# Edge scores of a graph attention block: scatter three tiles behind the row transfers instead of five

## The chip, the cores and the metric

The kernel runs on one core of a Trainium2 chip. The metric is the device time of one execution in microseconds (us). The engines are named as in the profile: PE (TensorE), DVE (VectorE), ACT (ScalarE), POOL (GpSimd) and SP (SyncE). POOL and SP issue DMA transfers.

## The reference

The program is a chain of eight blocks on 625 nodes of width 768 with 20000 edges. The change touches the first of them alone, a graph attention block of two layers (8 heads, then 1 head). What its layers compute, cut from the reference:

```python
fs = (x @ Ws + bs).reshape(-1, H, D)
fd = (x @ Wd + bd).reshape(-1, H, D)
e = jax.nn.leaky_relu(fs[src] + fd[dst], 0.2)
logits = jnp.einsum('ehd,hd->eh', e, attn)
m = jax.ops.segment_max(logits, dst, num_segments=N)
ex = jnp.exp(logits - m[dst])
denom = jax.ops.segment_sum(ex, dst, num_segments=N)
alpha = ex / denom[dst]
out = jax.ops.segment_sum(alpha[:, :, None] * fs[src], dst, num_segments=N)
...
x = x + _L0_gnn_ref(_layernorm(x, axis=-1), src, dst, ...)
x = x + _L0_ffn_ref(_layernorm(x, axis=-1)[None], ...)[0]
```

The 20000 edges are padded to 160 tiles of 128 edges. The lines that matter here are the second pair: for each edge a row of `fs` and a row of `fd` are fetched, added, passed through the leaky ReLU and weighed into one logit per head.

## The kernel before

Each of the two layers has an edge-scoring stage, the function `edge_scores` (line 632). It is one block of instructions per engine, and it ends when every engine has ended. The stage with 8 heads is called the first stage here, the one with 1 head the second.

**The chain of a tile.** For tile n, POOL issues two indirect DMAs (`gather`, lines 694 to 699): 128 rows of `from_dram` into slot n mod 8 of `source_rows`, 128 rows of `to_dram` into the same slot of `target_rows` (776 or 769 numbers a row). DVE waits until both have landed, adds them (line 732), weighs the sum (line 742 or 744) and, with 8 heads, reduces it (line 750). The score of the tile is finished by a small add (line 756, in `finish`), which DVE makes only behind the adding and weighing of the next tile, except for the last of each eight tiles. Then POOL scatters the 128 scores by an indirect DMA into a grid in DRAM with one cell for each pair of nodes (`scatter`, lines 701 to 708). The scatter waits for the tile's score, and for the landing of the scatter before it that wrote the same grid: in the first stage there is one grid, in the second there are two in turn.

**The order on POOL** is written out by hand. In turn n POOL issues the gather of tile n and then the scatter of tile n - `LAG`; the last `LAG` turns have a scatter alone. POOL works in order, so a scatter whose score isn't there holds the gathers behind it. The same wait is what keeps a gather from writing into a slot that DVE still reads.

**What else runs in the stages.** ACT, DVE (`from_hot`, line 738) and PE build a count of the edges between each pair of nodes (lines 738, 803, 806, 829 to 832). At tile 80 DVE stops scoring, takes the finished counts out of PSUM (`save_counts`) and works on them: in the first stage by lines 774, 775 and, eight tiles later, 779; in the second by the two adds of lines 787 and 788. In the second half of the second stage SP loads weights of a later block (lines 904 and 906), PE multiplies them and ACT saves the products. In both stages SP loads weights for merged score vectors (line 395). After the first stage's last tile DVE saves the second counts and the merged vectors (line 427).

Behind each stage stands the function `attend`, whose first instructions are SP's loads of lines 964 and 966; they read the grid.

Of the kernel before, what the change touches and what calls it, by code (L numbers as in the profile page):

```python
# [631 lines left out]
def edge_scores(nc, m, g, coef, heads, grids, passes, saves, vectors, spare):  # L632
# [10 lines left out]
    with ExitStack() as ctx:  # L643
# [34 lines left out]
            made = free[:, 0:2 * D].rearrange("p (s d) -> p s d", s=2)  # L678
            third = free[:, 2 * D:2 * D + 4 * (HID + 1)].rearrange("p (s k f) -> p s k f", s=2, k=2)
        strip_saved, strip_turned = m.c["strip_saved"], m.c["strip_turned"]  # L680
        LAG = 5
        EARLY, LATER = 3, (10, 20)
        assert C == 2 or EARLY + len(LATER) == len(merger.items)

# [6 lines left out]
        with nc.Block(no_gpsimd_drain=True) as block:  # L691
            @block.gpsimd
            def _(pool):
                def gather(n):
                    j = n % U
                    for to, table, row in ((source_rows, from_dram, m.from_row), (target_rows, to_dram, m.to_row)):
                        nc.gpsimd.indirect_dma_start(  # L697
                            out=to[:, j], out_offset=None, in_=table,
                            in_offset=bass.IndirectOffsetOnAxis(ap=row[:, n:n + 1], axis=0)).then_inc(landed[j].sem, 16)

                def scatter(n):
                    pool.wait_ge(scored.sem, scored.at(n + 1))
                    k = n % G
                    if n >= G:
                        pool.wait_ge(scattered[k].sem, scattered[k].at(16 * (n // G)))
                    nc.gpsimd.indirect_dma_start(  # L706
                        out=grids[k], out_offset=bass.IndirectOffsetOnAxis(ap=m.cell[:, n:n + 1], axis=0),
                        in_=score[:, n % U], in_offset=None).then_inc(scattered[k].sem, 16)

                if heads > 1:  # L710
                    pool.wait_ge(m.c["zeros_out"].sem, m.c["zeros_out"].at(16 * m.clearing))
                for n in range(ET + LAG):
                    if n < ET:
                        gather(n)
                    if n >= LAG:
                        scatter(n - LAG)
                for slot in scattered:
# [214 lines left out]
def attend(nc, m, relations, heads, width, values, out, grids=None, broad=None, near=None, logs=(), late=None):  # L932
# [10 lines left out]
    with ExitStack() as ctx:  # L943
# [11 lines left out]
        with nc.Block(no_gpsimd_drain=True) as block:  # L955
# [31 lines left out]
            def _(dve):  # L987
# [34 lines left out]
                def save(t, h):  # L1022
                    u = t * Hn + h
                    s = u % 2
                    dve.wait_ge(p_ready.sem, p_ready.at(u + 1))
                    if R > 1:
                        steps.then(nc.vector.tensor_reduce(share[:, s, 0:1], mass[:, u % 4, :], AX_X, ALU.add))
                        steps.then(nc.vector.tensor_scalar(share[:, s, 0:1], share[:, s, 0:1], 1e-16, None, ALU.add))
                    else:
                        steps.then(nc.vector.tensor_scalar(share[:, s, 0:1], mass[:, u % 4, 0:1], 1e-16, None, ALU.add))  # L1030
                    steps.then(nc.vector.reciprocal(share[:, s, 1:2], share[:, s, 0:1]))
                    dve.wait_ge(o_ready.sem, o_ready.at(u + 1))
                    if parts == 1:
                        src, dst = m.psum[:, 4 + 2 * s, 0:w], out[:, t, h * w:(h + 1) * w]
                    else:
                        src = m.psum[:, 4 + 2 * s:6 + 2 * s, 0:w]
                        dst = out[:, t, 0:width].rearrange("p (c w) -> p c w", c=parts)
                    nc.vector.tensor_scalar(dst, src, share[:, s, 1:2], None, ALU.mult).then_inc(o_saved.sem, 1)

                units = [(t, h) for t in range(T) for h in range(Hn)]  # L1040
                LAG = 3
                for n, unit in enumerate(units):
                    scores(*unit)
                    if n >= LAG:
                        save(*units[n - LAG])
                for unit in units[-LAG:]:
# [149 lines left out]
def gat_v2_block(nc, m, g):  # L1196

    with ExitStack() as ctx:
# [11 lines left out]
        for layer, (heads, names) in enumerate(((8, ("W1s", "b1s", "W1d", "b1d", "attn1")), (1, ("Wos", "bos", "Wod", "bod", "attno")))):  # L1210
            attn = g["L0_gnn_" + names[4]]
            with ExitStack() as inner:
                sb1 = scratch(nc, m, inner)
                fs = sb1("fs", [P, T, D + heads], F32)
                coef = sb1("attn_row", [P, D], F32)
                loads = ((coef[:], attn.rearrange("h c -> (h c)").partition_broadcast(P)),)
                with ExitStack() as products:
                    sb2 = scratch(nc, m, products)
                    fd = sb2("fd", [P, T, D + heads], F32)

                    jobs = [Job(g["L0_gnn_" + w], rows, bias=g["L0_gnn_" + b], merged=m.merged["L0_2"][:, k] if layer else None, vector=coef, heads=heads,
                                scores=lambda t, rows=rows: rows[:, t, D:D + heads], bias_by=coef, to_dram=dram)
                            for k, (w, b, rows, dram) in enumerate(((names[0], names[1], fs, m.from_dram[heads]), (names[2], names[3], fd, m.to_dram[heads])))]
                    projection = Projection(nc, m, sb2, jobs, loads)
                    before(projection)
                    projection.run(m.HT, clear=(layer == 0))
                grids = [m.grid] if heads == 8 else m.grid1

                passes, saves = ((0, 1), (3, 0)) if layer == 0 else ((2,), (1, 2))
                edge_scores(nc, m, g, coef, heads, grids, passes, saves, score_vectors(g, f"edges_{layer + 1}"), out)  # L1230
                attend(nc, m, 1, heads, D // heads, [fs], out, grids=grids, logs=(3,), late=0 if layer == 0 else None)
# [1365 lines left out]
```

## Time and profile before

| | |
|---|---|
| median of 3 runs | 4034.47 us (4034.18 to 4039.49) |
| the profiled execution | 4040.32 us, of which the span from its first to its last instruction 4038.6 us |
| first edge-scoring stage | gathers from 145.27, the next stage's first load at 866.25 us |
| second edge-scoring stage | gathers from 1100.91, the next stage's first load at 1771.78 us |
| POOL row transfers and scatters in both | 960 issues, 1029.3 us busy |

An instruction of an engine stands with its start and its duration. POOL's instruction for an indirect DMA is the issue alone; the data land later. The idle time before an instruction stands in brackets, with what ended it; `issue` means that the profile shows no wait. Where a scatter waits for a score and for a landing, the bracket names the one that came last by the profile. Tiles are counted from the first gather of the stage, beginning with 0.

### The profile page before, as it was taken

What the parts mean: (1) busy time and instruction counts of PE and PEld (TensorE: products, weight loads), DVE (VectorE), ACT (ScalarE), POOL (GpSimd) and SP (SyncE); (2) the same over time, 40 slices, a digit from 0 to 9 for tenths busy, and PEclk for the clock granted to TensorE, in tenths of its full rate; (3) what the DMA queues carried; (4) which work ended last, traced back from release to release, by engine and by line L of the source; (5) the groups of instructions that cost most, each with busy time, mean ns of one, the idle gap of its engine ahead of it and who ended that gap; (6) DMA issues with size and microseconds to landing.
All of it is one profiled execution on the core that took longest, in us unless ns stands there. A gap on an engine that the chain in (4) does not pass through costs nothing. (4 is left out here: it accounts for less than half of the span.)

```text
span 4038.6 us, 41975 instructions
## 1 busy us (share of the span) xinstructions
PE 2986.1 (74%) x12361; PEld 1810.5 (45%) x12450; DVE 1807.6 (45%) x3668; ACT 1234.4 (31%) x1974; POOL 1257.5 (31%) x1118
## 2 busy tenths in 40 slices
PE   4777677766888745533788659779768979789995
PEld 2333333345444412222555334775445545556663
DVE  4577787768165654436366341751320011311111
ACT  0467687645077710011133110650211000000000
POOL 0477677730077777740033000520100000010001
PEclk9999999978899976765889879899879989789998
DMA  7566767653287789944321010110104110136622
GB/s 284 201 193 197 205 195 223 189 180 124 81 249 219 215 311 335 323 146 137 134 79 41 20 65 24 49 52 24 49 14 121 56 48 24 71 114 224 230 87 78
DMA packets 171240, 566.68 MB, mean 140 GB/s; under 512 B 44898, under 2 KB 54498, under 8 KB 167396
## 3 DMA queue, kind: packets, MB, share of 16 engines
q0 software_dynamic: 65840, 275.56, 22.6%
q1 hardware_dynamic: 105268, 289.41, 20.3%
q8 instruction: 77, 1.26, 0.1%
q14 instruction: 55, 0.45, 0.0%
HBM read 566.31 MB, written 69.34 MB: 157 GB/s over the span
## 5 line engine op out<-in xcount | busy, mean ns | idle before, releaser
L829 PE MATMUL psum<-from_hot,to_hot 128*128 128x512 bf16 x2313 | 618.5, 396 | 270.8 <-DVE from_hot L738 217.3
L551 PE MATMUL psum<-weights,HT 128*128 128x384 f32 (+7 forms) x1800 | 570.7, 479 | 30.5 <-DVEq L575 14.6
L732 DVE TENSOR_TENSOR summed<-source_rows,target_rows 128x776 f32<-128x776 f32 (+1 forms) x320 | 308.9, 965 | 431.6 <-DMA target_rows<-to_rows,to_row 429.2
L697 POOL DMA_INDIRECT source_rows<-from_rows,from_row x320 | 352.3, 1101 | 475.4 <-POOLq L512 378.5
L806 ACT ACTIVATE to_hot<-distance,ones 128x640 bf16<-128x640 f16 x480 | 397.4, 828 | 264.9 <-PE psum L832 255.1
L829 PEld LDWEIGHTS psum<-from_hot,to_hot 128*128 128x128 bf16 x2400 | 218.8, 102 | 538.4 <-issue 207.6
L551 PEld LDWEIGHTS psum<-weights,HT 128*128 128x128 f32 x1800 | 339.3, 202 | 260.3 <-issue 72.7
L803 ACT ACTIVATE distance<-iota,minus_to 128x640 f16<-128x640 f16 x480 | 390.0, 813 | 186.0 <-PEq L512 186.0
L982 POOL TENSOR_SCALAR sum_t<-broad,scores 128x640 f32<-128x640 f32 x95 | 181.6, 1918 | 715.4 <-POOLq L1527 613.3
L706 POOL DMA_INDIRECT grid<-score,cell x320 | 349.3, 1092 | 163.0 <-issue 83.9
L697 POOL DMA_INDIRECT target_rows<-to_rows,to_row x320 | 327.7, 1024 | 99.5 <-issue 93.7
L1119 PE MATMUL psum<-values,turned_t 128*128 128x192 f32 (+2 forms) x1400 | 291.3, 364 | 19.3 <-PE psum L1105 13.1
L1119 PEld LDWEIGHTS psum<-values,turned_t 128*128 128x128 f32 x1400 | 223.0, 193 | 85.8 <-issue 26.1
L1105 PE MATMUL psum<-ident,probs 128*128 128x128 f32 x825 | 131.9, 303 | 148.9 <-ACT probs L1068 138.1
L873 PE MATMUL psum<-HT,counts 128*65 128x384 f32 x256 | 123.6, 645 | 137.2 <-DMA HT<-in_L_ffn_Wl 137.1
L2340 POOL DMA_INDIRECT tokens<-H,send x10 | 9.8, 984 | 667.6 <-POOLq L2165 664.9
L831 PE MATMUL psum<-to_hot,from_hot 128*128 128x512 bf16 x478 | 188.4, 394 | 0.6
L1105 PEld LDWEIGHTS psum<-ident,probs 128*128 128x128 f32 x825 | 105.0, 157 | 169.7 <-ACT probs L1068 153.0
L320 PE MATMUL psum<-ident,H 128*128 128x128 f32 x270 | 53.0, 375 | 159.3 <-DVE H L282 117.6
L1068 ACT ACTIVATE probs<-score_t,top 128x640 f32<-128x640 f32 x165 | 135.9, 827 | 111.1 <-DVE top L1020 111.0
L610 DVE COPY values<-psum 128x768 f32<-128x768 f32 (+1 forms) x40 | 39.6, 991 | 280.3 <-PE psum L551 280.3
L738 DVE TENSOR_SCALAR from_hot<-iota,counted 128x640 bf16<-128x640 f16 x480 | 162.8, 380 | 1.3 <-PE psum L832 1.3
(374 smaller groups left out, 4062.0 us busy)
## 6 DMA issues: line engine op xcount, KB each, us to landing
gate<-in_L_ffn_w_gate SPq DMA_DIRECT2D x18, 2304.0 KB, 8.5
up<-in_L_ffn_w_up SPq DMA_DIRECT2D x18, 2304.0 KB, 14.0
down<-in_L_ffn_w_down SPq DMA_DIRECT2D x18, 2304.0 KB, 19.0
HT<-in_L_ffn_Wl SPq DMA_DIRECT2D x32, 768.0 KB, 9.4
weights<-in_L_gnn_W SPq DMA_DIRECT2D x8, 2304.0 KB
log_t<-log_counts SPq DMA_DIRECT2D x50, 320.0 KB, 3.4
weights_turned<-in_L_gnn_W_turned SPq DMA_DIRECT2D x36, 384.0 KB, 8.1
grid<-zeros SPq DMA_DIRECT2D x5, 2560.0 KB, 22.1
```

What stands on the lines that cost most here:

```text
L551: ins = nc.tensor.matmul(m.psum[:, 3 * (u % 2) + c, 0:hi - lo], columns[:, k, t * P:(t + 1) * P], weights[:, j % 2, k, lo:hi], start=(k == ...
L697: nc.gpsimd.indirect_dma_start(out=to[:, j], out_offset=None, in_=table, in_offset=bass.IndirectOffsetOnAxis(ap=row[:, n:n + 1], axis=0)). ...
L706: nc.gpsimd.indirect_dma_start(out=grids[k], out_offset=bass.IndirectOffsetOnAxis(ap=m.cell[:, n:n + 1], axis=0), in_=score[:, n % U], in_ ...
L732: added = steps.mark(nc.vector.tensor_tensor(z, source_rows[:, j], target_rows[:, j], ALU.add))
L738: nc.vector.tensor_scalar(from_hot[:, (H * j + c) % HOTS], m.iota16[:], m.counted[:, passes[n_pass], bass.ds(tile, 1)], None, ALU.is_equal ...
L803: nc.scalar.activation(distance[:, j % 2], m.iota16[:], ACT.Abs, bias=m.minus_to[:, bass.ds(tile, 1)]).then_inc(far.sem, 1)
L806: nc.scalar.activation(to_hot[:, j % HOTS], distance[:, j % 2], ACT.Relu, bias=m.ones[:, 0:1], scale=-1.0).then_inc(to_ready.sem, 1)
L829: nc.tensor.matmul(wide(t), to_hot[:, slot, t * P:(t + 1) * P], from_hot[:, slot, 0:512], start=first, stop=last)
L831: nc.tensor.matmul(m.psum[:, T, :], columns, to_hot[:, slot, 0:512], start=first, stop=last)
L982: ins = nc.gpsimd.tensor_scalar(total[:, u % 2, r], broad[:, r * Hn + h], near[:, t, r * Hn + h:r * Hn + h + 1], None, ALU.add)
L1105: ins = nc.tensor.transpose(m.psum[:, b, (c % 4) * P:(c % 4 + 1) * P], probs[:, u % 2, r, c * P:(c + 1) * P], m.ident[:])
L1119: ins = nc.tensor.matmul(m.psum[:, 4 + 2 * (u % 2) + c, 0:w], turned[:, u % 2, r, k * P:(k + 1) * P], values[r][:, k, h * width + c * w:h ...
```

## The change

One number: the scatter in the loop on POOL follows the gather of its tile by three turns instead of five, in both stages.

```diff
         strip_saved, strip_turned = m.c["strip_saved"], m.c["strip_turned"]
-        LAG = 5
+        LAG = 3
         EARLY, LATER = 3, (10, 20)
```

The loop that uses it is unchanged:

```python
for n in range(ET + LAG):
    if n < ET:
        gather(n)
    if n >= LAG:
        scatter(n - LAG)
```

## Rows read from the trace of the kernel before

**Rows 1.** Busy time by stretch, POOL alone: stretch, length, busy (instructions), clock, DMA share, GB/s.
```profile
1127.00:1437.00 310.00, 242.02 (x224) 0.96 0.74 218
1437.00:1720.00 283.00, 220.12 (x203) 0.72 0.94 333
```

**Rows 2.** Waits of POOL, second stage: total us, times, longest.
```profile
POOL grid L706 <- DVE score L756: 9.1, 30, 0.3
```

**Rows 3.** Order of time (start, duration), second stage: score 50, target rows 53, scatter 50.
```profile
1315.08 0.15 DVE L756 TENSOR_TENSOR score<-part,summed 128x1 f32<-128x1 f32 x1
1316.31 0.95 POOL L697 DMA_INDIRECT target_rows<-to_rows,to_row  x1 [0.30 <-issue]
1325.82 0.99 POOL L706 DMA_INDIRECT grid<-score,cell  x1 [0.30 <-issue]
```

**Rows 4.** First stage, start: target rows 3, score 0, source rows 11 and 21.
```profile
154.25 1.67 POOL L697 DMA_INDIRECT target_rows<-to_rows,to_row  x1 [0.31 <-issue]
159.79 0.18 DVE L756 TENSOR_TENSOR score<-part,summed 128x8 f32<-128x8 f32 x1
187.83 1.13 POOL L697 DMA_INDIRECT source_rows<-from_rows,from_row  x1 [0.30 <-issue]
231.16 1.14 POOL L697 DMA_INDIRECT source_rows<-from_rows,from_row  x1 [0.30 <-issue]
```

**Rows 5.** First stage, middle: target rows 83, score 80, source rows 92.
```profile
506.00 0.95 POOL L697 DMA_INDIRECT target_rows<-to_rows,to_row  x1 [0.30 <-issue]
513.04 0.18 DVE L756 TENSOR_TENSOR score<-part,summed 128x8 f32<-128x8 f32 x1
547.96 1.17 POOL L697 DMA_INDIRECT source_rows<-from_rows,from_row  x1 [0.30 <-issue]
```

**Rows 6.** First stage, end: DVE's last work, scatter 159, the next stage's first load.
```profile
860.39 0.45 DVE L427 TENSOR_SCALAR merged_L<-psum 128x6 f32<-128x6 f32 x5
863.77 0.96 POOL L706 DMA_INDIRECT grid<-score,cell  x1 [1.87 <-DMA grid<-score,cell]
866.25 0.33 SPq L964 DMA_DIRECT2D log_t<-log_counts  x1
```

**Rows 7.** Second stage, start: target rows 3, score 0, source rows 8 and 11.
```profile
1109.75 0.95 POOL L697 DMA_INDIRECT target_rows<-to_rows,to_row  x1 [0.30 <-issue]
1115.33 0.16 DVE L756 TENSOR_TENSOR score<-part,summed 128x1 f32<-128x1 f32 x1
1126.87 0.97 POOL L697 DMA_INDIRECT source_rows<-from_rows,from_row  x1 [0.30 <-issue]
1138.36 0.97 POOL L697 DMA_INDIRECT source_rows<-from_rows,from_row  x1 [0.30 <-issue]
```

**Rows 8.** Second stage, middle: DVE's second large add, target rows 83, source rows 84, score 80.
```profile
1441.20 3.49 DVE L788 TENSOR_TENSOR out_rows<-out_rows,counts 128x3200 f32<-128x3200 f32 x1
1442.32 3.20 POOL L697 DMA_INDIRECT target_rows<-to_rows,to_row  x1 [0.30 <-issue]
1447.73 1.55 POOL L697 DMA_INDIRECT source_rows<-from_rows,from_row  x1 [0.30 <-issue]
1448.36 0.15 DVE L756 TENSOR_TENSOR score<-part,summed 128x1 f32<-128x1 f32 x1
```

**Rows 9.** Second stage beside other loads: target rows 103, 105, add 103, scores 102 and 103.
```profile
1527.65 0.95 POOL L697 DMA_INDIRECT target_rows<-to_rows,to_row  x1 [0.30 <-issue]
1535.49 0.95 POOL L697 DMA_INDIRECT target_rows<-to_rows,to_row  x1 [0.30 <-issue]
1536.05 0.96 DVE L732 TENSOR_TENSOR summed<-source_rows,target_rows 128x769 f32<-128x769 f32 x1 [3.19 <-DMA target_rows<-to_rows,to_row]
1537.93 0.28 DVE L756 TENSOR_TENSOR score<-part,summed 128x1 f32<-128x1 f32 x2
```

**Rows 10.** Second stage, end: scores 158 and 159, scatter 159.
```profile
1766.11 0.28 DVE L756 TENSOR_TENSOR score<-part,summed 128x1 f32<-128x1 f32 x2
1769.20 0.96 POOL L706 DMA_INDIRECT grid<-score,cell  x1 [0.30 <-issue]
```

## The prediction

> **What bounds the kernel now.** I read the stretches of the two edge-scoring stages first, then what POOL waits for, then the order of time on POOL and DVE around each place where a score could come late. The stages run from 145 to 866 us and from 1101 to 1772 us of the span. In each, 160 tiles pass one chain: POOL issues two row transfers (line 697), DVE adds the rows, weighs, reduces and writes the score (line 756), POOL issues the scatter (line 706). In the second stage POOL was busy 242.02 of 310 us with 224 issues, and 220.12 of 283 us with 203 [rows 1]. Each issue stands behind 0.3 us in which POOL waits for nothing that the profile shows (the 0.30 in the issue rows), so 224 x 0.3 = 67 us and 61 us belong to it as well: 309 of 310 and 281 of 283 us. POOL's issuing is the bound there: 310 / 224 x 3 = 4.15 us a tile in the first of these stretches, 4.18 us in the second. The scatters of the second stage were released by a score in 30 cases, never after more than 0.3 us [rows 2], which is the issue time alone: no real wait.
>
> What the reader should see is how much room there is. With five tiles between, scatter n stands behind the target rows of tile n+5; with three, behind those of tile n+3. Scatter n can then start 0.3 us after that issue ends, and is late if its score ends after this. In a quiet tile, number 50 of the second stage, the score ends at 1315.08 + 0.15 = 1315.23 us and the target issue of tile 53 at 1316.31 + 0.95 = 1317.26 us [rows 3]. The place is 1317.56: 2.3 us are left, where now, with the scatter at 1325.82 [rows 3], it is 10.6. So tiles like this one lose nothing. I made the same comparison for every tile; the exceptions are the first tiles of each stage, the middle of each stage, and single tiles of the second stage while other loads run.
>
> **The change part by part.** It removes and adds no instruction. The issues of 160 tiles stay, each gather moves behind two more scatters, each scatter before two more gathers. SP's queue is not touched and no other step lies on POOL in these stages. A late scatter now holds POOL: the gathers behind it on its queue wait, and DVE, later, for their rows.
>
> First stage, start. The target rows of tile 3 end at 154.25 + 1.67 = 155.92; score 0 ends at 159.79 + 0.18 = 159.97 [rows 4]. The scatter's place is 156.2: POOL stands 3.8 us. Scatter 0 then takes 1.3 us with its issue time, and gather 4 starts at 161.3. From gather 11 to gather 21 the stage takes 231.16 - 187.83 = 43.3 us, 4.33 a tile [rows 4]; gather 11 comes 7 tiles later, at 161.3 + 30.3 = 191.6, against 187.83: 3.8 us later. Two scatters of 1.3 us, now ahead of it, are 2.6 of that; the stop costs only 1.2, since in the kernel before the early issues were stretched (1.67 us where a quiet one takes 0.95).
>
> First stage, middle. At tile 80 DVE empties the counts first. In times of before, the target rows of tile 83 end at 506.00 + 0.95, the place of scatter 80 is 507.25, and score 80 ends at 513.04 + 0.18 = 513.22 [rows 5]: 6.0 us late. Gather 84 then starts at about 514.6, gather 92 after 8 x 4.33 us at 549.2, against 547.96 [rows 5]: +1.3. The other 4.7 us come back because the tiles after the middle were slow before (DVE, without a pause, stretched the issues). If large DVE operations still hold POOL there, as in the second stage below, it is +3.5. I take 2.5.
>
> First stage, end. Gathers are now 3.8 + 2.5 = 6.3 us later. Scatters after the last gather wait for one another's landing, 1.87 + 0.96 = 2.83 us each [rows 6]; two fewer stand there, -5.7. POOL's last scatter moves by +0.6. But DVE's own last work goes with the last tile: 860.39 + 0.45 + 6.3 = 867.1, where the next stage began at 866.25 [rows 6]. DVE becomes the last one, and with the same few tenths to the barrier the stage ends **1.2 us later**. If both recoveries are larger by 2 us it ends at best 1 earlier, if smaller, 4 later.
>
> Second stage, start. The place of scatter 0 is 1109.75 + 0.95 + 0.3 = 1111.0, and its score ends at 1115.33 + 0.16 = 1115.49 [rows 7]: 4.5 us late. From 1115.55 on, gather 8 follows after five scatters and four gathers, four tiles and 1.3 us: 1133.4 at 4.15 a tile, against 1126.87 [rows 7], +6.5. At the pace of tiles 8 to 11 before, (1138.36 - 1126.87) / 3 = 3.83 us [rows 7], it is +5.3. I take 6.0.
>
> Second stage, middle. Two adds of 3200 columns on DVE lie beside the target rows of tile 83, whose issue takes 3.20 us instead of 0.95 and ends at 1445.52; score 80 ends at 1448.36 + 0.15 = 1448.51 [rows 8], 2.7 us after the place. Gather 84 starts at 1448.57 + 1.3 = 1449.9 instead of 1447.73 [rows 8]: +2.1.
>
> Second stage, beside other loads. From 1437 to 1720 the DMA engines are busy 0.94 of the time [rows 1], and a row transfer can land late. One case: score 102 ends at 1537.93 + 0.15 = 1538.08 (DVE wrote two scores there, the first of them waited for the rows of tile 103); the place is 1535.49 + 0.95 + 0.3 = 1536.74 [rows 9]. It would be 1.34 us late. Five tiles of this stretch are late by 1.0 to 1.8 us, 6.8 in all, four earlier ones (8, 28, 29, 56) by 0.4 each, 1.7 in all. A stop delays the next issues too, and with them eases the following places, so I take three quarters of the 8.5, 6.3 us. The ends are 0 (every stop is given back) and 18 us (first rival).
>
> Second stage, end. Scores 158 and 159 end together at 1766.11 + 0.28 = 1766.39; the last scatter started at 1769.20, 2.8 us behind them [rows 10], since more scatters were still queued. With two fewer queued only 158 and 159 are left at that moment, and they start at 1766.45 and 1767.75: -1.45 against the move of the tiles. Together: 6.0 + 2.1 + 6.3 - 1.45 = **+12.95 us**. The scatter is the last work of this stage, so it all reaches the end.
>
> **Sum.** 1.2 + 12.95 = 14.2 us. The profiled execution took 4040.32 us, a span of 4038.6 and 1.7 around it, so the profiled span would become 4052.8; it lies 5.9 us over the median of 4034.47, on which the prediction stands: 4034.47 + 14.2 = 4048.7 us.
>
> **The rivals.** *The room is too small for the whole contended stretch.* If every tile there lands as late as tile 103 did, POOL runs at the pace of the loop itself: its target issue ended at 1527.65 + 0.95 = 1528.60, its add began at 1536.05 [rows 9], 7.45 us later; add to score 2.03, scatter 1.3, next gather 2.5: 13.3 us per three tiles, 4.43 a tile instead of 4.18. Times 71 tiles that is 18 instead of 6.3, and 4060 us. For it: DMA at 0.94. Against: most tiles land sooner; five of the 71 only are late by the comparison above. Beside this the Trainium skill (DMA: Bandwidth & Descriptors, section Queues, rings and completion order) says that a DMA engine takes turns between the queues that have work, a packet each. By that rule the row transfers would get half of the 333 GB/s under a standing load, 787 KB a tile (two of 128 x 769 numbers) in 4.7 us, and the stretch 39 us more; the pace of 4.18 us in that stretch [rows 1] does not agree, so the other loads must pause often enough.
>
> *The waits are hidden.* The starts cost only the two scatters (2.6 us), the stops of the contended stretch are all given back, the first stage ends level: 2.6 + 2.1 - 1.45 = 3.3, to 4038; with the start's 5.3, 4040.4. For it: POOL's stretched issues shrink when it stops, as the first stage's start shows. Against: at a pace in which POOL is busy or issuing 281 of 283 us, nothing can be made up.
>
> *Faster: POOL falls into a better step with DVE.* POOL issues are lengthened where they meet DVE adds; tiles 8 to 11 of the second stage ran at 3.83 us, without that, the rest at 4.15. If the stop at the start put POOL into that step for the other 148 tiles, it would give back 0.32 x 148 = 47 us: 4001 us. It decides from (14.2 + 8) / 0.32 = 70 tiles on. Against: when DVE starts follows from the landing, and landing follows POOL's own issue by the same time with three tiles as with five, so the step should stay. The Trainium skill (SBUF — State Buffer, section Who interferes with whom) says that a DVE instruction with two SBUF inputs and a GpSimd instruction that reads SBUF exclude each other, the second waiting for the end of the first. The 3.20 us beside the 3.49 us add [rows 8] agree, and by that rule where the two meet, not how many transfers are under way, makes an issue long.
>
> **How the numbers follow.** Forecast 0.58, contended loop 0.13, hidden 0.23, faster 0.06. The range reaches from 4037.5 (the hidden case) to 4064 (the contended loop, with the first stage at its 4); left out are the faster case and tails of the others. A measurement of this kernel tells 0.2% from no change, 8.1 us. Slower by more: the contended loop and nine tenths of the forecast, 0.13 + 0.53 = 0.66. Within: the hidden case and the low end of the forecast, 0.28. Faster: 0.06.
>
> **What would show it.** In the changed kernel scatter 0 of each stage should start within 0.1 us of its score, POOL standing 3 to 5 us there, 4 to 6 us in the middle of the first stage, 2 to 3 in that of the second; in quiet tiles scatters should go 0.3 us after the target issue; the second stage should take some 13 us more, the first one to two. It is wrong if the pace of the quiet tiles changes (then step with DVE counts), if the first stage's middle shifts gather 92 by more than 8 us, or if more than a dozen scatters wait after tile 86 of the second stage.

## The result and the profile after

The changed kernel took 4065.58 us (median of 7 runs, 4043.34 to 4072.58), the kernel before 4034.47 us in its 7 (4026.49 to 4039.54). The two medians lie 31.1 us apart. The ratio of the runs on record, which is used from here on, is 1.0061, with a 95% interval from 1.0041 to 1.0082: 24.6 us slower, between 16.5 and 33.1. The profiled execution shows the same: 4065.58 us with a span of 4063.9, against 4040.32 and 4038.6, +25.3 us. Executions of one kernel lie up to some 30 us apart (26 further runs of the kernel before: 4021.01 to 4053.30), so the sizes below are means over several profiled executions where there are several.

The rows below are those of the changed kernel that answer to the rows of before.

A quiet tile, number 50 of the second stage (score 50, target rows 53, scatter 50), as [rows 3]:

```profile
1329.05 0.16 DVE L756 TENSOR_TENSOR score<-part,summed 128x1 f32<-128x1 f32 x1
1330.28 0.95 POOL L697 DMA_INDIRECT target_rows<-to_rows,to_row  x1 [0.30 <-issue]
1331.53 1.46 POOL L706 DMA_INDIRECT grid<-score,cell  x1 [0.30 <-DMA grid<-score,cell]
```

The scatter starts 0.30 us behind the target issue and 1331.53 - 1329.21 = 2.32 us behind its score: the place and the 2.3 us of room that the prediction had worked out.

The start of the first stage (target rows 3, score 0, scatter 0), as [rows 4]:

```profile
153.70 1.54 POOL L697 DMA_INDIRECT target_rows<-to_rows,to_row  x1 [0.30 <-issue]
159.12 0.16 DVE L756 TENSOR_TENSOR score<-part,summed 128x8 f32<-128x8 f32 x1
159.57 0.98 POOL L706 DMA_INDIRECT grid<-score,cell  x1 [4.32 <-DVE score L756]
```

POOL stands 4.32 us, of which 0.3 is its issue time. The middle of the first stage (target rows 83, score 80, scatter 80, source rows 84; source rows 92), as [rows 5]:

```profile
510.19 0.95 POOL L697 DMA_INDIRECT target_rows<-to_rows,to_row  x1 [0.30 <-issue]
517.24 0.16 DVE L756 TENSOR_TENSOR score<-part,summed 128x8 f32<-128x8 f32 x1
517.68 0.99 POOL L706 DMA_INDIRECT grid<-score,cell  x1 [6.54 <-DVE score L756]
518.97 1.05 POOL L697 DMA_INDIRECT source_rows<-from_rows,from_row  x1 [0.30 <-issue]
...
559.49 0.97 POOL L697 DMA_INDIRECT source_rows<-from_rows,from_row  x1 [0.30 <-issue]
```

The stop is 6.2 us, and then eight tiles take 559.49 - 518.97 = 40.5 us, with a second stop of 1.5 us among them, at scatter 81. In the kernel before, source rows 84 started at 508.55 (the row below) and source rows 92 at 547.96 [rows 5], 39.4 us. The eight tiles give nothing of the first stop back.

```profile
508.55 0.97 POOL L697 DMA_INDIRECT source_rows<-from_rows,from_row  x1 [0.30 <-issue]
```

The end of the first stage (scatter 159, DVE's last work, the next stage's first load), as [rows 6]:

```profile
870.28 0.96 POOL L706 DMA_INDIRECT grid<-score,cell  x1 [1.87 <-DMA grid<-score,cell]
870.34 0.46 DVE L427 TENSOR_SCALAR merged_L<-psum 128x6 f32<-128x6 f32 x5
872.76 0.33 SPq L964 DMA_DIRECT2D log_t<-log_counts  x1
```

From the last scatter's start to the next stage's load are 872.76 - 870.28 = 2.48 us, as before the change (866.25 - 863.77 [rows 6]). DVE ended at 870.80, 1.96 us ahead of the load: POOL's scatter is still last here. In two of the four executions with three tiles in the first stage it was not. In the second profile of the changed kernel scatter 159 started at 867.44 us, and the load came 0.32 us behind DVE's last work:

```profile
869.72 0.46 DVE L427 TENSOR_SCALAR merged_L<-psum 128x6 f32<-128x6 f32 x5
870.50 0.33 SPq L964 DMA_DIRECT2D log_t<-log_counts  x1
```

The start of the second stage (target rows 3, score 0, scatter 0, source rows 4; then source rows 9 and scatter 6), as [rows 7]:

```profile
1113.37 0.95 POOL L697 DMA_INDIRECT target_rows<-to_rows,to_row  x1 [0.30 <-issue]
1118.97 0.16 DVE L756 TENSOR_TENSOR score<-part,summed 128x1 f32<-128x1 f32 x1
1119.41 0.99 POOL L706 DMA_INDIRECT grid<-score,cell  x1 [5.09 <-DVE score L756]
1120.70 1.02 POOL L697 DMA_INDIRECT source_rows<-from_rows,from_row  x1 [0.30 <-issue]
...
1142.03 1.49 POOL L697 DMA_INDIRECT source_rows<-from_rows,from_row  x1 [0.30 <-DMA grid<-score,cell]
...
1145.26 1.62 POOL L706 DMA_INDIRECT grid<-score,cell  x1 [0.30 <-DMA grid<-score,cell]
```

The middle of the second stage (target rows 83, score 80, scatter 80), as [rows 8]:

```profile
1458.16 3.20 POOL L697 DMA_INDIRECT target_rows<-to_rows,to_row  x1 [0.31 <-issue]
1464.20 0.15 DVE L756 TENSOR_TENSOR score<-part,summed 128x1 f32<-128x1 f32 x1
1464.63 1.58 POOL L706 DMA_INDIRECT grid<-score,cell  x1 [3.28 <-DVE score L756]
```

In both starts and both middles the scatter starts 0.28 to 0.29 us behind the end of its score (1119.41 - 1119.13, for one).

A late tile beside the other loads, number 133 of the second stage (target rows 136, add 133, score 133, scatter 133), as [rows 9]:

```profile
1692.32 0.95 POOL L697 DMA_INDIRECT target_rows<-to_rows,to_row  x1 [0.30 <-issue]
1692.53 0.96 DVE L732 TENSOR_TENSOR summed<-source_rows,target_rows 128x769 f32<-128x769 f32 x1 [5.40 <-DMA target_rows<-to_rows,to_row]
1694.41 0.16 DVE L756 TENSOR_TENSOR score<-part,summed 128x1 f32<-128x1 f32 x1
1694.84 0.99 POOL L706 DMA_INDIRECT grid<-score,cell  x1 [1.58 <-DVE score L756]
```

DVE had waited 5.40 us for the rows, and the scatter comes 1.28 us after its place. The end of the second stage (scores 158 and 159, scatters 158 and 159), as [rows 10]:

```profile
1798.34 0.28 DVE L756 TENSOR_TENSOR score<-part,summed 128x1 f32<-128x1 f32 x2
1798.77 0.96 POOL L706 DMA_INDIRECT grid<-score,cell  x1 [3.39 <-DVE score L756]
1800.03 0.96 POOL L706 DMA_INDIRECT grid<-score,cell  x1 [0.30 <-issue]
```

The waits of POOL's scatters for a score in the second stage, as [rows 2] (total us, times, longest):

```profile
POOL grid L706 <- DVE score L756: 24.2, 21, 5.1
```

Without 0.3 us of issue time each that is 24.2 - 21 x 0.3 = 17.9 us of waiting; before it was 9.1 - 30 x 0.3, nothing. Of these 3.1 us are spent at scatter 158, behind which no gather is left to hold.

Last, the groups of POOL's instructions by line in the contended part of the second stage, changed kernel (1470 to 1790 us), then the kernel before (1452 to 1758 us): count, busy us, mean ns, then the idle time before them and what ended it.

```profile
L706 POOL DMA_INDIRECT grid<-score,cell x75 | 86.7, 1155 | 30.1 <-issue 14.6 <-DVE score L756 10.0 <-DMA grid<-score,cell 5.5
L697 POOL DMA_INDIRECT target_rows<-to_rows,to_row x74 | 80.6, 1089 | 22.6 <-issue 20.4 <-DMA grid<-score,cell 2.1
L697 POOL DMA_INDIRECT source_rows<-from_rows,from_row x74 | 78.8, 1065 | 22.6 <-issue 21.6 <-DMA grid<-score,cell 0.9
```

```profile
L706 POOL DMA_INDIRECT grid<-score,cell x74 | 78.6, 1062 | 23.9 <-issue 14.0 <-DVE score L756 8.2 <-DMA grid<-score,cell 1.6
L697 POOL DMA_INDIRECT source_rows<-from_rows,from_row x74 | 79.8, 1079 | 22.6 <-issue 21.3 <-DMA grid<-score,cell 1.2
L697 POOL DMA_INDIRECT target_rows<-to_rows,to_row x74 | 78.8, 1065 | 22.6 <-issue 20.1 <-DMA grid<-score,cell 2.4
```

In these two profiles the scatters cost more on both sides of the bar: 30.1 - 23.9 = 6.2 us more idle time ahead of them, and 86.7 - 78.6 = 8.1 us more in the issues themselves (one more of them is 1.1 of it). The gathers' issues hardly changed. Only the idle time repeats. Over three executions of each kind, from tile 93 to 159, POOL's idle time was 61.4 to 62.2 us with five tiles and 67.4 to 72.0 with three; all its issues together took 212.8 to 219.0 us with five and 215.0 to 218.7 with three.

**Where the time went, piece by piece.** Each edge-scoring stage was cut at the starts of the source rows of tiles 0, 12, 79, 93 and 159 and of the last scatter. Means in us over the profiled executions: first stage with five tiles over five executions, with three over four; second stage over three and three (the kernel before, its changed form, both a second time, and the experiments that leave the stage in question as it is in one of the two).

| piece | forecast | five tiles | three tiles | difference |
|---|---|---|---|---|
| first: start (0 to 12) | +3.8 | 46.9 | 50.8 | +3.8 |
| first: quiet (12 to 79) | 0 | 293.9 | 295.0 | +1.1 |
| first: middle (79 to 93) | +2.5 | 66.7 | 73.3 | +6.5 |
| first: 93 to 159 | 0 | 292.1 | 293.7 | +1.6 |
| first: end | -5.7 | 20.0 | 13.7 | -6.3 |
| **first stage** | **+0.6** | **719.6** | **726.5** | **+6.9** |
| second: start | +6.0 | 41.9 | 50.8 | +8.9 |
| second: quiet | +1.3 | 280.1 | 283.7 | +3.6 |
| second: middle | +2.1 | 62.9 | 66.0 | +3.0 |
| second: 93 to 159, beside loads | +5.0 | 277.5 | 286.0 | +8.5 |
| second: end | -1.45 | 10.9 | 9.6 | -1.3 |
| **second stage** | **+12.95** | **673.4** | **696.0** | **+22.7** |

The two stages together are 29.6 us longer, inside the interval of the timed runs. (The prediction's +1.2 for the first stage goes to the next stage's first load, since DVE was expected to be its last engine; for the last scatter it had +0.6. To that load the stage took 722.1 us with five tiles and 729.3 with three, +7.2. The 6.3 us for single late tiles of the second stage are divided here as the prediction counted them, 6.8 parts beside the loads and 1.7 ahead of the middle, tile 8 of the start among these.)

### The profile page after: what moved, and what is told of

It is laid out like the page before. It is cut to its first block and busy times, and to the rows that moved or that the text cites. A ratio compares the mean times of both kernels' runs of the same rounds, so it can differ in the third digit from the quotient of the medians.

```text
span 4063.9 us, 42064 instructions
## 1 busy us (share of the span) xinstructions
PE 2989.5 (74%) x12450; PEld 1806.8 (44%) x12450; DVE 1808.6 (45%) x3668; ACT 1233.9 (30%) x1974; POOL 1263.2 (31%) x1118
## 3 DMA queue, kind: packets, MB, share of 16 engines
q0 software_dynamic: 65840, 275.56, 22.7%
## 5 line engine op out<-in xcount | busy, mean ns | idle before, releaser
L829 PE MATMUL psum<-from_hot,to_hot 128*128 128x512 bf16 x2400 | 632.5, 396 | 283.8 <-DVE from_hot L738 244.2
L706 POOL DMA_INDIRECT grid<-score,cell x320 | 358.1, 1119 | 191.8 <-issue 82.6
```

Of the source, the lines that this page charges most:

```text
L706: nc.gpsimd.indirect_dma_start(out=grids[k], out_offset=bass.IndirectOffsetOnAxis(ap=m.cell[:, n:n + 1], axis=0), in_=score[:, n % U], in_ ...
L829: nc.tensor.matmul(wide(t), to_hot[:, slot, t * P:(t + 1) * P], from_hot[:, slot, 0:512], start=first, stop=last)
```

## The experiments

The theory of the prediction, A: each tile whose score comes after the scatter's place stops POOL, the stops of the two stages add, and the tiles between are free. Its first rival, B: the cost is one of the loop, so that any shorter distance makes every turn a little slower. A second: the cost comes from the other loads alone. And a refinement of A, called D: what counts is how far the gathers may run ahead of the scores, and not where the scatters stand in the order.

**Four tiles.**

```diff
-        LAG = 5
+        LAG = 4
```

> The scatter follows by four tiles in both stages. From first gather to last scatter the two stages take 718.5 and 668.3 us with five tiles, 725.6 and 695.5 with three. Theory A (the cost is the sum of the stops at late scores, plus the issues that DVE lengthens after them): by the places of before, scatter 0 is late by 0.5 us in the first stage and 1.9 in the second, scatter 80 by 2.1 and 0, hardly any other tile; so 718 to 722 and 668 to 674 us, the kernel 0 to 10 us over the one with five. Rival B (what counts is the number of row transfers under way, each tile less costs the same): half of the way, 722 and 682, the kernel some 13 to 16 us over.

Measured: a median of 4036.81 us against 4031.85 of before, ratio 1.0003 (0.9982 to 1.0023). In the profiled execution five scatters are late: 0.70, 0.70 and 0.33 us in the first stage, 2.16 and 0.15 in the second. The stages are 717.0 and 673.4 us. Scatters that waited for a score, second stage:

```profile
POOL grid L706 <- DVE score L756: 9.0, 22, 2.5
```

Going from five tiles to four costs nothing that these runs can tell, at most 0.2%; the loss comes with the step to three. (Scatter 80 of the first stage came 0.70 us late where 2.1 had been expected.)

**Two tiles.**

```diff
-        LAG = 5
+        LAG = 2
```

> Two tiles. Theory A (a quiet tile keeps 2.3 us at three tiles and loses one pace of 4.15 us for each tile less, so at two it is late by 1.9 us, every tile): nearly every scatter is late, except after the last of eight tiles. The pace is that of the loop: from a scatter 1.3 us to the next gather, 2.5 for it, 3.7 to its add, 2.6 to the score before it, 0.3 to the scatter, 10.4 us for two tiles, 5.2 a tile; the stages take 830 us or a little less instead of 727 and 696, the kernel some 4250 to 4310 us. Rival B (every tile of depth costs the same): 740 and 710 us, the kernel about 4080.

Measured: 4395.09 us in a single run, beside 4040.24 of before. The stages are 854.4 and 884.7 us. Scatters that waited for a score, first stage and second:

```profile
POOL grid L706 <- DVE score L756: 242.8, 115, 11.7
...
POOL grid L706 <- DVE score L756: 268.8, 102, 11.5
```

With two tiles the place comes a tile's time earlier, some 4.2 us, where three leave 2.3 us of room: now quiet tiles are late too, over a hundred in each stage. 5 and 4 tiles are equal, 3 costs 0.6%, 2 costs 9%: a cliff, as A has it, and not B's slope. A's own figures were too low here, 830 us a stage and at most 4310 us in all: its pace of 5.2 us a tile was met in the quiet part of the first stage (5.23), not in that of the second (5.38), and the middles were longer still (82.5 and 94.8 us for their 14 tiles).

**Three tiles in one stage alone.**

```diff
-        LAG = 5
+        LAG = 3 if heads > 1 else 5
```

> Three tiles in the first stage alone, five in the second. Theory A (the stages pay separately): first stage 725 us, second 668, the kernel 5 to 9 us over the one with five. Rival C (the second stage's 27 us come from what the first one leaves behind, or from chance of the single profile): second stage well over 675 here too, the kernel 20 or more over.

```diff
-        LAG = 5
+        LAG = 5 if heads > 1 else 3
```

> Three tiles in the second stage alone, five in the first. Theory A: first stage 718, second 690 to 696 us, the kernel 18 to 27 us over the one with five, and its runs scatter widely, as those of the changed kernel do. Rival C: second stage near 668, the kernel within 8 us.

Measured: first stage alone 4037.45 us, ratio 1.0013 (0.9998 to 1.0027); second stage alone 4052.38 us, ratio 1.0040 (1.0021 to 1.0059). Together 1.0053, against 1.0061 for both at once: within these intervals the stages pay separately, and the second carries about three quarters. (The interval of the first stage alone just includes no change.) In the first the changed stage took 728.9 us and the other 677.2; in the second 702.2, more than the 690 to 696 expected, and 719.9.

**The order of five, the waits of three.** The scatters keep their places, but each waits for the score two tiles later, so that the gathers can be no further ahead of the scores than in the changed kernel.

```diff
-                    pool.wait_ge(scored.sem, scored.at(n + 1))
+                    pool.wait_ge(scored.sem, scored.at(min(n + 3, ET)))
```

> The order on POOL stays that with five tiles, but scatter n also waits for the score of tile n + 2. Gathers then run no further ahead of the scores than with three, while the scatters stay where they were. Theory D (the wait holds the gathers, and that is the whole cost): late scatters at the same tiles as in the changed kernel, 0 and 80 first; first stage 726 to 731 us (the same stops, and the two scatters more behind the last gather), second 688 to 697. Rival E (the place of the scatters among the gathers sets the pace, not the depth): near 719 and 670 us.

Measured: 4066.7 us, ratio 1.0070 (1.0044 to 1.0097); the stages are 724.1 and 695.6 us, as with three tiles. The start of the second stage (target rows 5, score 2, scatter 0):

```profile
1120.92 1.16 POOL L697 DMA_INDIRECT target_rows<-to_rows,to_row  x1 [0.30 <-issue]
...
1127.15 0.15 DVE L756 TENSOR_TENSOR score<-part,summed 128x1 f32<-128x1 f32 x1
1127.59 1.65 POOL L706 DMA_INDIRECT grid<-score,cell  x1 [5.51 <-DVE score L756]
```

Scatter 0 has had its own score for 6 us and stands 5.2 us for that of tile 2. This is D: the time is lost although the scatters keep their places, because POOL may be only three tiles ahead of DVE. In the second stage that is the whole loss (695.6 us, 696.0 in the mean of three tiles). In the first stage's middle the order has a part as well: the eight tiles behind the stop took 37.7 us here and 40.3 to 40.5 with the order of three. The two scatters that the change moves ahead of the early gathers, 2.6 us in the prediction, only change places within the stage: here they stand behind, the start is 48.4 us where the changed kernel has 51.0, and the end 12.3 where that has 9.6.

**The other loads after the second stage.** SP holds the loads of the later block's weights until the last score is there, and DVE saves the merged vectors behind its last sixteen tiles instead of ahead of them. Once with five tiles, once with three (`LAG = 3` besides).

```diff
-                    turns(half, TURNS - 2)
+                    turns(half, TURNS)
                     merger.empty_bank(dve)
-                    turns(TURNS - 2, TURNS)
...
+                    sp.wait_ge(scored.sem, scored.at(ET))
                     for e in range(experts + 1):
```

> Five tiles. In the second half of the second stage SP's expert loads (and the PE work on them) start only when the last score is made, and the merged vectors are emptied after that, so the kernel is some 280 us longer; only the scoring is read. Gathers 93 to 159 took 274 to 280 us beside the loads. Both theories: 270 to 276 us without them. It is the base for the next one.

> The same move of the expert loads, with three tiles. Theory A (late scatters behind the middle of the second stage come from row transfers that land late beside these loads): no late scatter from 86 to 156, gathers 93 to 159 within 2 us of loads_after5, and the second stage's scoring 12 to 16 us longer than there (its start and its middle). Rival F (once POOL has stood at a score, it stays tied to the scores): ten or more late scatters there all the same, gathers 93 to 159 some 10 us longer.

Measured: 4255.04 and 4281.56 us (what ran beside the stage now follows it; only the stages are compared). The second stage is 669.1 and 680.5 us, 11.4 apart instead of 22.7. From tile 93 to 159 the two take 272.3 and 273.2 us. With three tiles one scatter of that part waited for a score, number 158 with its end (1461 to 1779 us):

```profile
POOL grid L706 <- DVE score L756: 3.3, 1, 3.3
```

So the lateness there comes with the loads and the work of PE and ACT on them, which this edit moves together, and its price is that piece. That they cause everything falls: the second stage's start is still 10.0 us longer with three tiles (51.7 against 41.7), and the first stage 8.3.

**DVE's large operations cut short.** Three tiles, and lines 775, 779, 787 and 788 on 5 columns instead of 3200.

```diff
-        LAG = 5
+        LAG = 3
...
-                    nc.vector.tensor_tensor(rest, rest, counts[:], ALU.subtract).then_inc(emptied.sem, 1)
+                    nc.vector.tensor_tensor(rest[:, :, 0:1], rest[:, :, 0:1], counts[:, :, 0:1], ALU.subtract).then_inc(emptied.sem, 1)
```

> Three tiles; DVE's operations at lines 775 and 779 in the first stage and at 787 and 788 in the second are cut from 3200 columns to 5, which leaves most of the masked logarithms and of the count of the last relation uncomputed, so only the two scoring stages are read. Theory A (the stop at scatter 80 is as long as DVE's pause beyond the depth, and an issue beside such an add lasts as long as the add): scatter 80 late by 2.5 to 3.5 us in the first stage instead of 6.2, not late in the second instead of 3.0; the issues of tile 83 in the second stage 1.0 to 1.6 us instead of 3.2; first stage 4 to 9 us shorter than the changed kernel's 725.6, second 5 to 9 shorter than 695.5. Rival G (POOL stops there for another reason, DMA traffic of the counts): stops and issues unchanged.

Measured: 4045.48 us, the stages 710.6 and 685.2. The middle of the first stage (target rows 83, score 80, scatter 80), then that of the second (line 788, target rows 83, scatter 80):

```profile
507.38 0.95 POOL L697 DMA_INDIRECT target_rows<-to_rows,to_row  x1 [0.31 <-issue]
510.57 0.16 DVE L756 TENSOR_TENSOR score<-part,summed 128x8 f32<-128x8 f32 x1
511.01 0.99 POOL L706 DMA_INDIRECT grid<-score,cell  x1 [2.68 <-DVE score L756]
...
1440.63 0.17 DVE L788 TENSOR_TENSOR out_rows<-out_rows,counts 128x5 f32<-128x5 f32 x1
...
1443.41 1.55 POOL L697 DMA_INDIRECT target_rows<-to_rows,to_row  x1 [0.30 <-issue]
1445.49 1.58 POOL L706 DMA_INDIRECT grid<-score,cell  x1 [0.53 <-DVE score L756]
```

The stops shrink from 6.2 to 2.4 us and from 3.0 to 0.2. The eight tiles from 84 on take 36.0 us instead of 40.5. So DVE's large operations make most of the stop; 2.4 us of it stay in the first stage. Of the eight tiles the four right behind the stop hardly changed (18.9 us, 19.8 in the changed kernel); the four around line 779 did (17.1 instead of 20.7). The second stage has no such slow tiles to lose: there the eight took 36.4 us instead of 34.0. The first stage became 15 us shorter than in the changed kernel, where 4 to 9 had been expected, and the second 10.3 where 5 to 9 had. Of the 15 us, 9.7 lie in the middle; 3.4 lie in the quiet tiles ahead of it, which the edit does not touch.

**Three tiles in the quiet part alone** (second stage, turns 16 to 71).

```diff
+                done = 0
+                for n in range(ET):
+                    gather(n)
+                    lag = 3 if heads == 1 and 16 <= n < 72 else LAG
+                    while done <= n - lag:
+                        scatter(done)
+                        done += 1
...
```

> Five tiles everywhere, but three in the second stage while tiles 16 to 71 are gathered: none of its first tiles, not its middle and not the stretch beside the expert loads. In the changed kernel the gathers 12 to 79 took 283.1 us in the second stage, with second3 288.3, before 279.4. Theory A (three tiles cost nothing where no score is late): at most two late scatters (27 and 28, some 0.7 us each), gathers 12 to 79 in 279 to 282 us, second stage 668 to 677 us. Rival B (a smaller depth costs something for every tile): 283 us or more for these gathers.

Measured: 4056.32 us in a single run, beside 4034.21 of before; second stage 684.3 us, more than the 668 to 677 of A. Two scatters are late, by 0.68 and 0.70 us. But tiles 12 to 79 took 283.9 us, and 93 to 159, again with five tiles, 284.2, more than in any other execution with five there (274.4 to 280.4). And some 1.4 of the 283.9 us are the change-over itself: turn 16 holds three scatters and took 8.48 us, turns 72 and 73 hold none and took 2.69 and 2.79, 14.0 us where three turns of 4.18 take 12.5. The run does not decide between a free quiet part and one that costs.

**Both kernels once more.** Nothing is edited but an empty line at the end.

> The changed kernel once more, for a second profile. Theory A: first stage 724 to 730 us with late scatters at 0, 80 and 81 alone, second 693 to 703 us with some 20 late ones; what differs by 10 us or more between executions lies between or behind the two stages. Rival C (chance inside the stages): a stage that differs by over 10 us from 725.6 or 695.5.

> The kernel with five tiles once more. Theory A: first stage 717 to 720 us, second 668 to 678 us, no late scatter; gathers 93 to 159 of the second stage between 274 and 281 us.

Measured: three tiles 4059.74 us (stages 723.7 and 690.4), five tiles 4041.86 (722.4 and 674.6). Three of these stages lie 0.3 to 2.6 us outside the ranges expected; none differs by the 10 us of C. The pieces repeat, above all the starts (50.1 and 50.8 with three, 48.4 and 41.9 with five). The quiet part of the second stage does not: with three tiles 279.6 us here, 283.1 in the profile shown and 288.3 in the kernel with three tiles in that stage alone; with five 279.3 to 280.6.

## Why the prediction was right in direction and too small

**Right.** The place of a scatter and the room of 2.3 us in a quiet tile came out to 0.02 us. The stops at scores that come late stand where they were expected: POOL stood 4.0 us at the start of the first stage (forecast 3.8), 4.8 in the second (4.5), 6.2 at tile 80 of the first (6.0) and 3.0 of the second (2.7). Each is 0.2 to 0.3 us larger, because a scatter starts 0.28 us behind its score and not 0.06. The end of each stage gave back what was forecast, -6.3 and -1.3. With few and short stops there is no loss to be seen (four tiles), with stops in most tiles there is a large one (two).

**Wrong: the first stage's middle.** The step "the other 4.7 us come back because the tiles after the middle were slow before" failed. It set the eight tiles after the stop at 4.33 us each, 34.6 us; they took 40.3 to 40.5 us in the four executions with three tiles, where five executions with five tiles had 38.6 to 40.3. POOL's time in a piece is its issues and the idle time between them. In this piece the idle time grew by the stops, from 15.1 to 22.8 us, and the issues shrank from 51.7 to 50.6: 1.1 us came back and not 4.7. The tiles were slow before for a reason that the stop does not remove. In order of time, changed kernel:

```profile
535.18 0.97 DVE L732 TENSOR_TENSOR summed<-source_rows,target_rows 128x776 f32<-128x776 f32 x1 [1.38 <-DMA target_rows<-to_rows,to_row]
535.26 1.71 POOL L697 DMA_INDIRECT target_rows<-to_rows,to_row  x1 [0.30 <-issue]
...
543.61 3.49 DVE L779 TENSOR_TENSOR HT<-HT,out_rows 128x3200 f32<-128x3200 f32 x1
544.84 3.08 POOL L697 DMA_INDIRECT target_rows<-to_rows,to_row  x1 [0.30 <-issue]
```

The issue beside line 779 takes 3.08 us instead of 0.95, and others that begin just behind a DVE add take 1.71. How far behind decides it: in the quiet part of the second stage, in six executions, an issue that began 0.1 to 0.2 us behind the start of such an add took 1.61 to 1.71 us, one 0.4 to 0.5 behind it 1.33 to 1.42, one 0.8 to 0.9 behind it 0.95 to 1.03. The Trainium skill (SBUF — State Buffer, section Who interferes with whom) has the rule for it, that a DVE instruction with two SBUF inputs and a GpSimd instruction that reads SBUF exclude each other. These rows agree, and so does the run with short operations, where the issue of target rows 83 in the second stage took 1.55 us instead of 3.20. Of the 6.5 us that this piece costs, 2.5 were in the sum; its upper bound of 3.5 was too low as well. That DVE becomes the first stage's last engine came true in two of the four executions with three tiles; in the profile shown POOL stayed last. To the last scatter the stage is +6.9 instead of +0.6, to the next stage's first load +7.2 instead of +1.2.

**Mis-sized: the second stage's start.** +8.9 instead of 6.0. The stop itself moved source rows 4 by 6.0 us (16.14 us after the stage's first gather instead of 10.10), as forecast (5.85). The step that failed is the one behind it, that the tiles then go on at a pace between the 3.83 us that they had before from tile 8 to 11 [rows 7] and the 4.15 of the quiet tiles. In the changed kernel source rows 8 and 11 started at 1137.33 and 1151.18 us, 4.62 us a tile (4.38 and 4.55 in the two other executions with three tiles; 3.99 and 3.88 in those with five): scatter 5 came 0.70 us late, and issues were 1.49 and 1.62 us long (rows above) where a short one takes 0.95 to 0.99. The good step of those tiles, which the prediction named as a possible gain for others, was lost where it stood.

**Mis-sized: beside the loads.** +8.5 instead of 5.0, or +6.8 if the execution with three tiles in the quiet part alone counts among those with five. The prediction saw five late tiles of 6.8 us together and took three quarters. In the profile 14 scatters from tile 87 to 156 were late, most by 0.1 to 0.25 us and four by more than 1, by 7.1 us together: over the dozen that the prediction had set as a mark against itself. In the two other executions with three tiles there it was 19 scatters, 6.9 us, and 16, 11.7 us. That the 7.1 lie so near the 6.8 is luck: none of the five tiles that the comparison picks out in the trace of before (102, 109, 124, 126 and 132) was late in the profile shown, and ten of the 14 waits come only from the 0.28 us between a score and its scatter, which the prediction had at 0.06. The term that was mis-sized is the part given back: it was put at a quarter, and POOL's idle time in this piece grew by 7.1 us in the mean (61.8 to 68.9), its issues by 1.2. The first rival's loop, 4.43 us a tile, was not reached either: 286.0 / 66 = 4.33.

**Open: the quiet tiles.** The prediction gave them nothing but 1.3 us for four single tiles. They have room in all runs with three tiles but for one or two scatters each, 0.7 us late; yet the second stage's quiet part was 3.6 us longer in the mean, between -0.5 and +8.2 against the mean of five tiles. What differs is the issues and not the waits: POOL's idle time there was 61.3 to 63.3 us with five tiles and 61.9 to 63.2 with three, its issues 217.3 to 219.1 with five and 221.2, 217.0 and 225.1 with three, the last in the execution of 288.3 us. That one had 23 issues of over 1.4 us in this stretch, the two others with three 19 and 12, the ones with five 9 to 11; most of them began within 0.4 us behind the start of a DVE add. One execution with three tiles took no longer than those with five (279.6 us), so three tiles do not force it; whether they make it more frequent the runs do not settle.

**The rivals.** That the waits are hidden (4038 to 4040 us) is excluded by the interval. On the prediction's base the ratio gives 4059 us (the median itself was 4065.58), and the range reached to 4064 by the first rival's loop, which did not occur: that it comes so near the result is in part luck. No better step of POOL appeared that would have made the kernel faster. The sum was too small because it counted the stops rightly and then let the tiles behind them give part back: behind the first stage's middle, behind the second stage's start and beside the loads they gave back little or nothing. (The first stage's start did, as forecast.)

None of the versions is faster than the kernel before; with four tiles it is level.

## What to carry to other kernels

In this kernel the distance by which a producer runs ahead of its consumer's result was worth nothing measurable between five tiles and four, 0.6% at three, where the few late tiles stop it, and 9% at two, where the quiet tiles do. List, for each tile, the end of the result against the place of its release, with the first tiles and every interruption of the consumer, and keep a distance that leaves the quiet tiles room and covers the large interruptions. When an engine that is busy all the time is stopped, count the whole stop, and don't let it recover by a faster pace afterwards unless the cause of the slow pace is removed by the stop itself. To tell depth from order, keep the order and lengthen the wait alone.

## What was not expected of the hardware

The stretch between the two stages, from the last scatter to the first gather, which the change does not touch, took from 225.1 to 238.7 us in the profiled executions. The same multiplications of PE in it, in the kernel with three tiles in the second stage alone (225.1 us) and in the second profile of the kernel before (233.2 us):

```profile
L1119 PE MATMUL psum<-fs,turned_t 128*128 128x96 f32 x400 | 53.9, 283 | 11.6 <-PE psum L1105 10.7 <-DVE out_rows L1038 0.6
```

```profile
L1119 PE MATMUL psum<-fs,turned_t 128*128 128x96 f32 x400 | 59.4, 302 | 11.6 <-PE psum L1105 10.7 <-DVE out_rows L1038 0.6
```

One took a mean of 283 ns, the other 302. The difference goes with the granted clock of PE: its mean over the stretch, as a share of full speed, was 0.86 in the first and 0.83 in the second. In the other profiles the stretch took 225.7 us at 0.87, 229.0 at 0.85, 233.5 and 234.3 at 0.83, and 236.8 to 238.7 at 0.81 to 0.82; only the run with two tiles falls out of this order (237.4 at 0.83). Why the clock was granted differently the runs do not show. With three tiles in the first stage the stretch took 233.5 to 238.7 us, with five or four 225.1 to 237.1; the two overlap, and whether the distance has a part in it stays open. This spread of a stretch that both kernels share is as large as half of what the change costs, so a single execution tells little of the total; at one distance the first stage repeated to some 5 us and the second to 9 to 12.
